# A GRU decoder with attention: scores written as columns, gate sums fused into scans, 24-column gate matmuls, and three idle matmuls in place of six

**Profiler page.** One profiled execution on the slowest core, in us unless ns is written; L12 is line 12 of the kernel. 1 busy time (PEld: TensorE's weight loads), 2 busy tenths in 40 slices (PEclk: granted clock), 3 DMA queues, 4 the chain that ended last, 5 costly groups with the idle time before them and its releaser, 6 DMA issues. The chain is left out here.

```text
span 1122.9 us, 49418 instructions
## 1 busy us (share of the span) xinstructions
PE 986.7 (88%) x17689; PEld 735.8 (66%) x17690; DVE 865.7 (77%) x5542; ACT 618.2 (55%) x2240; POOL 254.0 (23%) x722
## 2 busy tenths in 40 slices
PE   5766449989099999999999999999999999999972
PEld 2555315555057777777777777777777777777751
DVE  4897634444568888888888888888888888888877
ACT  4453213333046666666666666666666666666640
POOL 3443245666411111111111111111111111111111
PEclk9798669999589999999999999999999999999995
DMA  9700921110100000000000000000000000000000
GB/s 294 230 1 1 153 45 31 38 33 23 48 1 1 0 0 0 0 0 0 0 0 0 0 0 0 0 0 0 0 0 0 0 0 0 0 0 0 0 1 19
DMA packets 31602, 25.86 MB, mean 23 GB/s; under 512 B 10205, under 2 KB 24426, under 8 KB 31322
## 3 DMA queue, kind: packets, MB, share of 16 engines
q1 hardware_dynamic: 30074, 22.49, 7.7%
q0 software_dynamic: 1504, 3.09, 0.9%
HBM read 19.91 MB, written 5.66 MB: 23 GB/s over the span
## 5 line engine op out<-in xcount | busy, mean ns | idle before, releaser
L1295 PE MATMUL pair<-enc_gate,ident_bf 128*128 128x384 bf16 x1536 | 295.4, 329 | 0.0
L1269 PE MATMUL pair<-prob,enc_gate 128*128 128x12 bf16 x9216 | 269.5, 173 | 0.0
L1269 PEld LDWEIGHTS pair<-prob,enc_gate 128*128 128x128 bf16 x9216 | 250.9, 96 | 0.0
L1295 PEld LDWEIGHTS pair<-enc_gate,ident_bf 128*128 128x128 bf16 x1536 | 129.6, 98 | 117.8 <-issue 51.7
L1226 POOL TENSOR_TENSOR neg_h<-state,halves 128x4 f32<-128x4 f32 x256 | 51.3, 201 | 629.1 <-DVE state L1411 629.1
L1309 ACT ACTIVATE bent<-enc_pre,hp 128x128 f32<-128x128 f32 x512 | 177.8, 394 | 8.6
L1332 DVE TENSOR_TENSOR prob<-prob 128x16 f32<-128x16 f32 x512 | 89.5, 175 | 85.3 <-ACT prob L1324 76.5
L1344 DVE TENSOR_TENSOR_SCAN arg<-steps,pair 128x24 f32<-128x24 f32 x768 | 126.9, 193 | 8.9
L1324 ACT ACTIVATE prob<-masked,neg_max 128x16 f32<-128x16 f32 x256 | 78.7, 308 | 70.1 <-DVE masked L1403 70.1
L1356 DVE TENSOR_TENSOR args<-enc_pre,hp 128x256 f32<-128x256 f32 x256 | 108.9, 425 | 4.3 <-ACT hp L1306 2.6
L1319 ACT ACTIVATE mix_terms<-new_arg 128x4 f32<-128x4 f32 x256 | 52.8, 206 | 106.8 <-DVE new_arg L1395 106.8
(11 more groups left out here) (241 smaller groups left out, 1687.9 us busy)
## 6 DMA issues: line engine op xcount, KB each, us to landing
W_sb<-in_L_ffn_W_dram SPq DMA_DIRECT2D x8, 1024.0 KB, 9.6
rows<-slots_in SPq DMA_DIRECT2D x31, 64.5 KB, 1.8
slots_in<-zeros SPq DMA_DIRECT2D x1, 1984.0 KB, 19.9
moe_g<-in_L_ffn_gamma_dram SPq DMA_DIRECT2D x1, 1024.0 KB, 19.3
moe_b<-in_L_ffn_beta_dram SPq DMA_DIRECT2D x1, 1024.0 KB, 12.6
gathered<-y_tok SPq DMA_DIRECT2D x8, 128.0 KB, 2.5
resid<-in_x_dram SPq DMA_DIRECT2D x1, 512.0 KB, 4.4
ctx_tok<-in_ctx_dram SPq DMA_DIRECT2D x1, 512.0 KB, 5.6
```

The source lines that it names most:

```text
L1269: last = e.matmul(to, enc_gate[:, g * CHUNKS + q, i, at:at + H], upper(prob[:, g, :, q, :]), start=False, stop=True, skip_group_check=True)
L1295: e.matmul(pair[2 + g][:, HALF + P:2 * HALF], ident_bf[:, :], enc_gate[:, n, 0, :], start=True, stop=True)
```

**Timings so far.**

| | before |
|---|---|
| median of 3 runs | 1124.26 us (1124.08 to 1127.13) |
| the profiled execution's own time | 1124.61 us |
| span of the profile | 1122.9 us |
| TensorE (PE) busy | 986.7 us, 88% |
| weight loads (PEld) busy | 735.8 us, 66% |
| VectorE (DVE) busy | 865.7 us, 77% |
| ScalarE (ACT) busy | 618.2 us, 55% |
| GpSimd (POOL) busy | 254.0 us, 23% |

**Reference program.**

```python
def step(h, x_t):
    hid = jnp.broadcast_to(h[:, None, :], (Bn, Sn, Hn))
    combined = jnp.concatenate([hid, enc_hiddens], axis=2)
    score = jnp.tanh(jnp.einsum('bsk,kh->bsh', combined, W_att))
    score = jnp.einsum('bsh,h->bs', score, V_att[:, 0])
    attn = jax.nn.softmax(score, axis=-1)
    context = jnp.einsum('bs,bsh->bh', attn, enc_hiddens)
    inp = jnp.concatenate([x_t, context], axis=1)
    gz, gr, gh = jnp.split(inp @ Wi + b, 3, axis=1)
    rz, rr, rh = jnp.split(h @ Uh, 3, axis=1)
    z = jax.nn.sigmoid(gz + rz)
    r = jax.nn.sigmoid(gr + rr)
    hh = jnp.tanh(gh + r * rh)
    h_new = z * h + (1.0 - z) * hh
    return (h_new, h_new)
```

**Change tried.**

- The score is computed twice. Once as before (`rep_ps`), for the maximum alone. Then 16 small single-precision matmuls for each group, with 128x32 pieces of `bent` as weights and one column of `V_rows` as the moving operand, write it as columns straight into `score_ps`, whose other columns were set to the mask once before the loop. The transpose and the mask addition on VectorE go, and the exponential reads PSUM.
- Each gate matmul writes its 12 columns twice (24 columns). For gate N the second copy, six places further in the same row of 12, holds the state's share apart from the context's: one scan of 48 values gives both sums. For R and Z nothing reads the second copy.
- `rest_h`, `reset_h`, `mix_terms` and their four VectorE instructions go: a scan of 8 makes the candidate's argument, a scan of 12 in place of 8 mixes the state. N is computed ahead of Z.
- The second remainder of the state moves to the head of the half-step in which it is used, ahead of the exponentials' remainders.
- The input terms move from the head of a half-step's gates to behind the idle matmuls.
- Three idle matmuls in place of six. Before the loop come ten more, once.

```diff
             @block.gpsimd   (half)
-                    e.tensor_tensor(neg_h[:, g, :], state[:, g, 0, :, 1], halves[:, :], ALU.mult).then_inc(s_neg_h, 1)
-                    e.wait_ge(s_neg_h, k + GROUPS)
-                    e.tensor_copy(hall[:, g * GB:(g + 1) * GB, bass.ds(t, 1)],
-                                  neg_h[:, g, :].rearrange("p (b o) -> p b o", o=1)).then_inc(s_kept, 1)
+                    e.tensor_tensor(hall[:, g * GB:(g + 1) * GB, bass.ds(t, 1)],
+                                    state[:, g, 0, :, MIX - 1:MIX], halves[:, :].rearrange("p (b o) -> p b o", o=1),
+                                    ALU.mult).then_inc(s_kept, 1)
+                    e.tensor_tensor(state[:, g, 0, :, 1], state[:, g, 0, :, MIX - 1], halves[:, :],
+                                    ALU.mult).then_inc(s_neg_h, 1)
...
             @block.tensor
+                    to = gate_ps(N, g).rearrange("p (b w n) -> p w n b", b=GB, n=PARTS)[:, 0:3:2, :, :]
+                    twice = state_parts(g).rearrange("p (w i) b o -> p w i (b o)", w=1).broadcast_to([P, 2, PARTS, GB])
                     for i in range(PARTS):
-                        e.matmul(rest_ps[g].rearrange("p (i b) -> p i b", b=GB), Uh_parts[:, i, at:at + H], state_parts(g),
-                                 start=False, stop=True, skip_group_check=True)
+                        e.matmul(to, Uh_parts[:, i, at:at + H], twice, start=False, stop=True, skip_group_check=True)
...
                 def gate(c, g):
                     at = GATE_COLS[c] * H
-                    to = gate_ps[c][g].rearrange("p (b n) -> p n b", n=TERMS)[:, 0:PARTS, :]
                     for q in range(CHUNKS):
+                        parts = upper(prob[:, g, :, q, :]).rearrange("p (o i) b -> p o i b", o=1)
                         for i in range(PARTS):
-                            last = e.matmul(to, enc_gate[:, g * CHUNKS + q, i, at:at + H], upper(prob[:, g, :, q, :]),
+                            last = e.matmul(gate_copies(c, g), enc_gate[:, g * CHUNKS + q, i, at:at + H],
+                                            parts.broadcast_to([P, COPIES, PARTS, GB]),
                                             start=False, stop=True, skip_group_check=True)
...
+                    if other is not None:
+                        e.wait_ge(s_total, other)
+                    for q in range(CHUNKS):
+                        for j in range(GB):
+                            col = q * GB + j
+                            last = e.matmul(score_ps[g][j * BLOCK:(j + 1) * BLOCK, col:col + 1],
+                                            bent[:, g, j, q * BLOCK:(q + 1) * BLOCK], V_rows[:, 0:1],
+                                            start=True, stop=True, tile_position=(0, j * BLOCK))
+                    last.then_inc(s_scored, 1)
...
                         previous_state(g, k)
                     if upd:
                         g, t, k = upd
-                        input_and_state_terms(g, t, k)
+                        state_terms(g, k)
                         prob_total(g, k)
                         gate(R, g)
+                        gate(N, g)
                         gate(Z, g)
-                        gate(N, g)
                     if att:
                         g, t, k = att
-                        score(g, k)
-                        for n in range(6):
-                            e.matmul(pair[2 + g][:, HALF + P:2 * HALF], ident_bf[:, :], enc_gate[:, n, 0, :],
-                                     start=True, stop=True)
+                        score(g, k, upd[2] if upd else None)
+                        idle(g, 3 if upd else 6)
+                        input_terms(g, t)
...
             @block.vector   (half)
+                        state_part(g, 2, k)
                         prob_part(g, 1, k)
                         prob_part(g, 2, k)
...
-                        e.tensor_reduce(rest_h[:, g, :], rest_ps[g].rearrange("p (i b) -> p b i", b=GB), AX.X,
-                                        ALU.add).then_inc(s_rest_h, 1)
...
-                        e.scalar_tensor_tensor(reset_h[:, g, :], tr[:, g, :], 1.0, rest_h[:, g, :],
-                                               ALU.add, ALU.mult).then_inc(s_reset, 1)
...
-                        e.tensor_tensor(new_arg[:, g, :], reset_h[:, g, :], arg[:, g, N, :, TERMS - 1],
-                                        ALU.add).then_inc(s_newarg, 1)
+                        e.tensor_tensor_scan(new_arg[:, g, :, :].rearrange("p b n -> p (b n)"),
+                                             reset[:, g, :, :].rearrange("p b n -> p (b n)"),
+                                             arg_new[:, g, :, :].rearrange("p b n -> p (b n)")[:, PARTS - 1::TERMS], 0.0,
+                                             ALU.mult, ALU.add).then_inc(s_newarg, 1)
...
-                        e.transpose(turned[:, g, :, :].rearrange("p q r -> p (q r)"), score_ps[g]).then_inc(s_turned, 1)
-                        e.tensor_reduce(neg_max[:, g:g + 1], score_ps[g], AX.X, ALU.max, negate=True).then_inc(s_max, 1)
-                        e.wait_ge(s_turned, k)
-                        e.tensor_tensor(masked[:, g, :, :], turned[:, g, :, 0:GB],
-                                        other_batch[:, :].rearrange("p (o b) -> p o b", o=1).broadcast_to([P, CHUNKS, GB]),
-                                        ALU.add).then_inc(s_masked, 1)
+                        e.tensor_reduce(neg_max[:, g:g + 1], rep_ps[g], AX.X, ALU.max, negate=True).then_inc(s_max, 1)
```

More of the change, by code:

```diff
@@ L1049, in second_remainder @@
                             ALU.subtract).then_inc(s_xg[2], 1)
-        state = sb("state", [P, GROUPS, PARTS, GB, 2])
-        neg_h = sb("neg_h", [P, GROUPS, GB])
+        MIX = 3
+        state = sb("state", [P, GROUPS, PARTS, GB, MIX])
         halves = sb("halves", [P, GB])
@@ L1057, in build_block @@
         TERMS = 2 * PARTS
-        steps = sb("steps", [P, GROUPS, GB, TERMS])
-        mix_steps = sb("mix_steps", [P, GROUPS, GB, 2])
+        ALL = 4 * PARTS
+        steps = sb("steps", [P, GROUPS, GB, ALL])
+        mix_steps = sb("mix_steps", [P, GROUPS, GB, MIX])
         s_select = sem("s_select")
@@ L1065, in state_parts @@
         def state_parts(g):
-            return upper(state[:, g, :, :, 1])
+            return upper(state[:, g, :, :, MIX - 1])
         with nc.Block() as block:
@@ L1110, in _ @@
                 e.memset(steps[:, :, :, 0:1], 0.0)
+                e.memset(steps[:, :, :, PARTS:PARTS + 1], 0.0)
+                e.memset(mix_steps[:, :, :, 1:2], 1.0)
                 e.affine_select(out=other_batch[:, :], in_=other_batch[:, :], compare_op=ALU.is_ge, fill=-1e30,
@@ L1117, in _ @@
                     cond = vecT[:, COND + g * GB:COND + (g + 1) * GB]
-                    e.tensor_scalar(state[:, g, 0, :, 1], cond, -2.0, 1.0, ALU.mult, ALU.mult).then_inc(s_state[0], 1)
-                    e.tensor_scalar(neg_h[:, g, :], cond, -1.0, 1.0, ALU.mult, ALU.mult).then_inc(s_neg_h, 1)
+                    e.tensor_scalar(state[:, g, 0, :, MIX - 1], cond, -2.0, 1.0, ALU.mult, ALU.mult).then_inc(s_state[0], 1)
+                    e.tensor_scalar(state[:, g, 0, :, 1], cond, -1.0, 1.0, ALU.mult, ALU.mult).then_inc(s_neg_h, 1)
                 second_remainder(e, 0)
@@ L1145, in build_block @@
             neg_max = sbc("neg_max", [P, GROUPS])
-            turned = sbc("turned", [P, GROUPS, CHUNKS, BLOCK])
-            masked = sbc("masked", [P, GROUPS, CHUNKS, GB])
             prob = sbc("prob", [P, GROUPS, PARTS, CHUNKS, GB])
             total = sbc("total", [P, GROUPS, GB])
-            arg = sbc("arg", [P, GROUPS, 3, GB, TERMS])
-            tr = sbc("tr", [P, GROUPS, GB])
+            arg = sbc("arg", [P, GROUPS, 2, GB, TERMS])
+            arg_new = sbc("arg_new", [P, GROUPS, GB, ALL])
+            reset = sbc("reset", [P, GROUPS, GB, 2])
             tz = sbc("tz", [P, GROUPS, GB])
[L1154 to L1157, removed]
+            new_arg = sbc("new_arg", [P, GROUPS, GB, 2])
             s_hp_ps = sem("s_hp_ps")
@@ L1163, in build_block @@
             s_score = sem("s_score")
-            s_turned = sem("s_turned")
+            s_scored = sem("s_scored")
             s_max = sem("s_max")
-            s_masked = sem("s_masked")
+            s_others = sem("s_others")
             s_prob = [sem(f"s_prob{i}") for i in range(PARTS)]
@@ L1172, in build_block, with gate_ps, gate_copies @@
             s_arg = [sem(f"s_arg{c}") for c in range(3)]
-            s_rest_h = sem("s_rest_h")
             s_tr = sem("s_tr")
             s_tz = sem("s_tz")
-            s_reset = sem("s_reset")
+            s_reset_zero = sem("s_reset_zero")
             s_newarg = sem("s_newarg")
             s_new = sem("s_new")
-            s_old = sem("s_old")
             s_share = sem("s_share")
-            hp_ps = [pair[g][:, 0:GB] for g in range(GROUPS)]
-            score_ps = [pair[g][:, P:2 * P] for g in range(GROUPS)]
```

(104 more changed lines are left out.)

16 lines of the change are left out of this document (removed).

**Predicted.** TensorE, 638 of 650 us busy, was taken to set the half-step: from 2.97 us to near 2.8, 0.18 us less, 256 times, is 46 us off 1124, giving 1078 us, range 1035 to 1145.

**Outcome.** New time over old: 0.9959, so close to no change.

The changed kernel takes 1121.09 us (median of 7 runs, 1116.83 to 1122.09) where the kernel before, in the same runs, takes 1124.6 us. The ratio is 0.9959, with a 95% interval of 0.9943 to 0.9975: faster by 0.4%, some 3.5 us, where 46 us were forecast.

The account below looks back on a forecast made before the run.

Parts of the forecast that it names:

- TensorE decides: In the decoder's half-step, TensorE's own sum, most likely near 2.8 us, sets the length: 0.18 us less, 256 times, 46 us.
- The sum for TensorE itself: TensorE's work in one changed half-step: 2.7 to 3.15 us, after idle matmuls give back about 0.45 and column scores add.
- 0.4 us less from exponentials to new state: One group's way from its exponentials to its new state on VectorE, estimated 0.4 us shorter; a recurrence takes two half-steps.
- The other leg, from state scan to exponentials: One group's way from its state scan to its exponentials, estimated 0.0 to 0.3 us shorter.
- The transpose, the mask and the small operations: On VectorE and along a group's recurrence, the change takes out transpose, mask and three small operations, and adds longer scans.
- Gate matmuls of 24 columns cost nothing: Gates on TensorE: 24 columns add no time, since 36 weight loads already set the pace, 0.98 us, 27 ns each.
- the 0.64 that was set as their most: Column scores on TensorE: 32 loads of 128x32 add 0.64 us at most, less where they overlap the score's 0.20 us drain.
- the fear for it: Loop's granted clock falls with half the idle work gone and column loads do not overlap: half-step 3.1 us, about 1158 us.

**Why the prediction was wrong.**

The direction was right and the time, 1121.09 us, lies in the range of 1035 to 1145; the size of the gain was wrong by more than ten times, 3.5 us where 46 were forecast. That the direction came out is luck as far as the reasoning goes: the gain did not come from TensorE, as forecast, but from 0.06 us on another path.

**The main cause of the outcome: the half-step is one ring of waits through both groups, closed by VectorE's program order, and the change shortened that ring by 0.06 us of 2.97.** The ring is state scan, projection, tanh, score and maximum of one group, and behind the maximum the state scan of the other group. What the change took off VectorE ahead of the maximum (0.30 us from the score's start to the maximum's) it put back behind it (0.25 us more from the maximum to the state scan), since the share, `tz` - 1, now stands between the two and the scan has to wait until it is finished. The candidate of the new state is ready at 807.55 us in the trace, the scan that needs it starts at 807.91. The share's old place ahead of the maximum is no longer free: gate Z now comes last, and `tz` is ready only as the maximum starts, at 807.41 us. Two runs show the ring in the changed kernel. With two idle matmuls in each half-step in place of three it took 1121.3 us, and with the share moved to GpSimd besides 1102.99 us, 0.9777 of the kernel before. This took 0.09 us out of the way from the maximum to the scan, 0.41 us in place of 0.50; the other 0.16 us of what was put back, no run took out, and none put the share back ahead of the maximum. For the kernel before, the ring is read from its timeline alone. The Trainium skill, "TensorE: Matmul & The Clock Gate", section "Architectural detail: the array is 16× 32×32, not 1× 128×128", says that ScalarE and VectorE are strict FIFOs. The trace agrees: the share's input is ready at 807.41 us, and the share starts at 807.62, behind the maximum.

**The failed step: "TensorE decides" the half-step, with 0.18 us less.** The prediction took TensorE's own work as what sets the half-step, and so as what gives the gain. That was read from a busy share of 638 of 650 us. But some of that work was idle matmuls that filled a wait, so a full TensorE was no proof of a limit; before each projection the weight loads already stood idle for about 0.15 us in the kernel before. The sum for TensorE itself, 2.7 to 3.15 us, was not far off: in the changed kernel its weight loads wait 0.19 us of a 2.91 us half-step for the tanh, so its own work is some 2.7 us, by an estimate from these rows. It does not decide. With two idle matmuls in place of three the changed kernel took 1121.3 us: a matmul less, and no time less. TensorE's order, with that wait in it, is a second limit just behind the ring: with the share on GpSimd three idle matmuls took 1114.41 us and two took 1102.99, so the same matmul was then worth 11.4 us.

**The mis-sized term: 0.4 us less from exponentials to new state.** This is the way of one group from its exponentials to its next state scan. The prediction did name VectorE's program order as a limit, but then added up only what one group's recurrence lost and gained. That leg went from 2.86 us (803.36 to 806.22) to 3.03 us (804.88 to 807.91), longer by 0.17. The operations that were added up were taken out, but the leg ends in VectorE's order behind the other group's maximum, and no sum of operation times along one group shows that. The other leg, from state scan to exponentials, was forecast at 0.0 to 0.3 us less, and that held: 3.08 us (803.25 to 806.33) became 2.79 (805.00 to 807.79).

**A cost that was not thought of: the turn of the loop.** Plain half-steps got 0.06 us shorter, about 11 us over the 193 of them, but the 63 with the loop's turn take 3.08 us, 0.11 more than before, which is 7 us back. The turn's 0.17 us lies between the state scan and the projection's weight load (0.40 us in place of 0.23). In the kernel before the turn does not show. Putting the input terms ahead of the idle matmuls left the turn's half-step at 3.02 us; what hid it before stays open.

**What held.** The transpose, the mask and the small operations did leave VectorE, 865.7 to 799.2 us of busy time. Gate matmuls of 24 columns cost nothing: 36 weight loads took 0.99 us against 0.98. The column scores' 32 loads took 0.47 us, under the 0.64 that was set as their most. The clock stayed at 1.00 in the loop, and the fear for it was well founded: with three idle matmuls and nothing else changed, the kernel before ran its loop at 0.50 and took 1216.19 us, and the changed kernel without the second copy of the gates' columns took 1359.43 us in one execution, at 0.50 in the loop, and 1116.49 us in another. At 0.50 the clock is at the lower of its two levels, 1.2 and 2.4 GHz. The Trainium skill, "TensorE: Matmul & The Clock Gate", section "What's actually happening", says that the throttled clock is the default and activity releases it. The first of these runs agrees, 0.50 with half the idle matmuls gone; the second came out either way and decides nothing.

**What to carry to other kernels.**

- When two chains are interleaved on an engine that works in program order, look for the ring that goes through both: an operation of one chain that stands ahead of the closing operation of the other joins them, and the ring, start to start, has to sum to the period (here 2.97 and 2.91 us). Only what shortens that sum is worth anything, until the next limit binds; count a small operation put directly ahead of its reader with its wait (0.29 us here, for 0.16 us of work).
- A filler that was sized to fit a wait makes its engine look like the limit. Take out one unit and see (here no gain), and do it again once the first limit is moved (here 11.4 us).
- A filler that holds the clock is not free to go: three of six idle matmuls gone from the kernel before, and nothing else changed, cost 7.8%. The margin should be seen in several executions.

**What the runs showed of the hardware that was not expected.**

- The clock in the loop can come out either way for the same program: of the changed kernel with gate matmuls of 12 columns in place of 24, one execution ran the loop at a granted clock of 0.50 and another took 1116.49 us, a difference of 243 us.
- Of 32 single-precision passes with 128x32 weights and one column, at four positions of the array in turn, all 32 loads took 0.47 us together, about 15 ns each, while a load of 128x128 in the gates takes 27 ns (36 in 0.99 us).
- One half-step in four became 0.17 us longer at the loop's turn, although the instructions there take as long as elsewhere to within 0.04 us; the wait of VectorE there is put down to "issue", time in which the engine waited for nothing that the profile shows:

```profile
DVE state L1367 <- issue: 5.5, 26, 0.2
```

That is a row of the waits of the changed kernel between 600 and 900 us (total us, times, longest us): 26 waits of 0.2 us in 102 half-steps, one for each turn.
